# Sixteen heads of causal top-k attention: query tiles of 32 rows from four heads instead of 64 rows from two

### What does this kernel compute?

```python
# x, ctx: (32, 256, 512) float32; 16 heads of 64
def attention(index, memory):            # index = layernorm(x), memory = ctx
    q, k, v = (einsum of index / memory / memory with Wq / Wk / Wv, per head)
    scores = einsum('bhtd,bhsd->bhts', q, k) * 64 ** -0.5
    scores = where(tril(ones(256, 256)), scores, -inf)
    thresh = top_k(scores, 25)[0][..., -1:]          # 25 = int(0.1 * 256)
    att = softmax(where(scores >= thresh, scores, -inf))
    out = einsum('bhts,bhsd->bhtd', att, v)          # heads side by side: (b, t, 1024)
    return out @ W_proj + b_proj
x = x + tanh(g_xattn) * attention(layernorm(x), ctx)
x = x + tanh(g_ffn) * fp8_gemm(layernorm(x) in bfloat16)   # 512 by 512, result bfloat16 + bias
```

### Which lines change?

Queries are cut into eight tiles of 32, and a tile holds the same 32 queries of four heads (two pairs). The eight tiles of two pairs are done in two units of four tiles: widths 256, 32, 128 and 160 in the even unit, 224, 64, 192 and 96 in the odd one. In the tile of 32 keys the 25th largest is the 8th smallest, so its scores are negated and one MAX8 finds it. A diagonal block's mask is added by a matmul for each head, and in the odd unit a further one clears the gap behind the narrower tile. Since both units need both pairs, q and k are projected two pairs ahead into four buffers; the product with v runs in even slots for two pairs at once; the head outputs of two pairs are copied and split together. The context's transposes move from slot 5 to slot 4, one v projection from slot 4 to slot 5, and two q/k projections stand in slot 7.

```diff
-S_AT = {3: 0, 0: 256, 1: 320, 2: 448}
-P_AT = {3: 0, 0: 256, 1: 384, 2: 512}
-BANK_AT = {3: 0, 0: 256, 1: 0, 2: 128}
-TILES = (3, 0, 1, 2)
-SIDE = {3: 0, 0: 0, 1: 1, 2: 1}
-S_LEN, P_LEN, BANK0 = 640, 768, 320
-WIDTH = {j: ROWS * (j + 1) for j in TILES}
+
+ROWS = 32
+HALVES = (((7, 0), (3, 4)), ((6, 1), (5, 2)))
+TILES = tuple(a + b for a, b in HALVES)
+WIDTH = {j: ROWS * (j + 1) for j in range(8)}
+SIDE = {7: 0, 0: 0, 3: 1, 4: 1, 6: 0, 1: 0, 5: 1, 2: 1}
+
+
+BANK_AT = {7: 0, 0: 256, 3: 0, 4: 128, 6: 0, 1: 256, 5: 0, 2: 256}
+HALF_LEN = ((288, 288), (320, 352))
+HALF_AT = ((0, 288), (576, 896))
+S_LEN, R_LEN, P_LEN = 1248, 576, 768
+S_AT = {j: HALF_AT[b][h] + BANK_AT[j] for b in range(2) for h in range(2) for j in HALVES[b][h]}
+P_AT = {j: 384 * h + BANK_AT[j] for b in range(2) for h in range(2) for j in HALVES[b][h]}
+R_AT = {7: 0, 3: 256, 4: 384, 6: 0, 1: 224, 5: 288, 2: 480}
+SHORT = 0
...
            ("qk", 3), ("v", 1, 0),
-           ("qk", 4), ("v", 1, 1),
-           ("qk", 5), ("tc", 0), ("tc", 1), ("ft",), ("qk", 6),
+           ("qk", 4), ("tc", 0), ("tc", 1),
+           ("qk", 5), ("v", 1, 1), ("ft",),
            ("fm", 0), ("fm", 1),
-           ("qk", 7)]
+           ("qk", 6), ("qk", 7)]
+V_SLOTS = {0: (0, 0), 1: (0, 1), 3: (1, 0), 5: (1, 1)}
...
-        qk_pair = sb("qk_pair", [P, 2, 2 * T])
+        qk_pair = sb("qk_pair", [P, 4, 2 * T])
         q_pair, k_pair = qk_pair[:, :, 0:T], qk_pair[:, :, T:2 * T]
         v_half = sb("v_half", [P, 2, TT, E])
-        scores = sb("scores", [P, 2, S_LEN])
-        rest = sb("rest", [P, S_LEN])
+        scores = sb("scores", [P, S_LEN])
+        short_neg = sb("short_neg", [P, ROWS])
+        rest = sb("rest", [P, R_LEN])
...
-                nxt = (p + 1) % PAIRS
+                nxt = (p + 2) % PAIRS
...
             def score(it, p):
 
                 u = PAIRS * it + p
-                if not has_unit(it, p + 1) or p == 0:
-                    pe.wait_ge(g_free, g_before(it) if p == 0 else g_count(it, ("qk", p - 1)))
+                b = p % 2
+                if b == 0:
+                    pe.wait_ge(g_free, g_before(it) if p == 0 else g_count(it, ("qk", 5 if p == 6 else p - 1)))
                 if has_unit(it, p - 1):
                     pe.wait_ge(scores_copied, 2 * u)
                 pe.sem_inc(pe_passed, 1)
                 for n in range(2):
                     for half in range(2):
-                        j = TILES[n] if half == 0 else TILES[3 - n]
+                        j = HALVES[b][half][n if (b, half) != (0, 1) else 1 - n]
                         at, w = BANK_AT[j], WIDTH[j]
-                        for h in range(2):
-                            mine, dst = half_of(h), half_of(h ^ SIDE[j])
-                            nc.tensor.matmul(ps_s[half][dst, at:at + w],
-                                             q_pair[mine, p % 2, j * ROWS:(j + 1) * ROWS], k_pair[mine, p % 2, 0:w],
+                        for h in range(4):
+                            mine, group, pair = half_of(h % 2), h ^ SIDE[j], (p - b + h // 2) % 4
+                            nc.tensor.matmul(ps_s[half][group * ROWS:(group + 1) * ROWS, at:at + w],
+                                             q_pair[mine, pair, j * ROWS:(j + 1) * ROWS], k_pair[mine, pair, 0:w],
                                              start=(n == 0), stop=False)
                 for half in range(2):
-                    pair = TILES[2 * half:2 * half + 2]
+                    pair = HALVES[b][half]
                     first, second = ((BANK_AT[j] + WIDTH[j]) // ROWS - 1 for j in pair)
                     blocks = ps_s[half][:].rearrange("p (b s) -> p b s", s=ROWS)
-                    for h in range(2):
-                        mine, dst = half_of(h), half_of(h ^ SIDE[pair[0]])
-                        last = nc.tensor.matmul(blocks[dst, first:second + 1:second - first, :], ident16[mine, mine],
-                                                causal[mine], start=False, stop=True)
+                    at, mask = slice(first, second + 1, second - first), causal[:, 0:2, :]
+                    gap = slice(first + 1, P // ROWS * 2) if b == 1 else None
+                    for h in range(4):
+                        mine, group = half_of(h % 2), h ^ SIDE[pair[0]]
+                        dst, one = blocks[group * ROWS:(group + 1) * ROWS], ident16[mine, h % 2 * HD:h % 2 * HD + ROWS]
+                        if gap:
+                            nc.tensor.matmul(dst[:, gap, :], one, causal[mine, 2:2 + gap.stop - gap.start, :],
+                                             start=False, stop=False)
+                        last = nc.tensor.matmul(dst[:, at, :], one, mask[mine], start=False, stop=True)
...
+                    for chunk, group, t0 in ((0, 0, 0), (0, 1, P), (1, 2, P)):
+                        for h in range(2):
+                            cols = slice((pair % 4) * P + h * HD, (pair % 4) * P + (h + 1) * HD)
+                            c, j = 2 * n + h, 4 if group else 0
+                            one, two = c ^ SIDE[j], c ^ SIDE[j + 2]
+                            probs = bass.AP(prob_t[:].tensor, group * 4 * P + one * ROWS,
+                                            [[12 * P, P], [2 * P + (two - one) * ROWS, 2], [P, 2], [1, ROWS]])
+                            last = nc.tensor.matmul(ps_x[half_of(h), n * T + t0:n * T + t0 + P],
+                                                    v_half[:, pair // 4, chunk, cols], probs,
+                                                    start=(group < 2), stop=(group != 1))
...
+                    if p < 6 and has_unit(it, p + 2):
                         project_qk(it, p)
-                    if has_unit(it, p - 3):
-                        times_v(it, p, 3)
+                    if p == 7 and has_unit(it, 8):
+                        project_qk(it, 6)
+                    if has_unit(it, p - 5):
+                        project_out(it, p, 5)
+                    if p % 2 == 0 and has_unit(it, p - 4):
+                        times_v(it, p, 4)
...
-                        if p == 5:
+                        if p == 4:
                             turn_c(it, 0)
                             turn_c(it, 1)
...
+                    if (b, half) == (0, 0):
+                        nc.scalar.mul(short_neg[:], ps_s[0][:, BANK_AT[SHORT]:BANK_AT[SHORT] + WIDTH[SHORT]], -1.0)
...
+                        if r > 0 and j != SHORT:
                             dve.wait_ge(vec_steps, found[j])
-                        found[j] = step(nc.vector.max(top[:, b, j, 8 * r:8 * r + 8],
-                                                      tile(scores, b, j) if r == 0 else tile(rest, None, j)))
+                        if r == 0 or j != SHORT:
+                            found[j] = step(nc.vector.max(top[:, b, n, 8 * r:8 * r + 8], found_in(r, j)))
+                        elif r == 1:
+
+                            step(nc.vector.max(top[:, b, n, K_TOP - 8:K_TOP], short_neg[:]))
                     if r < ROUNDS - 1:
-                        for j in TILES:
-                            dve.wait_ge(vec_steps, found[j])
-                            found[j] = step(nc.vector.match_replace(
-                                tile(rest, None, j), top[:, b, j, 8 * r:8 * r + 8],
-                                tile(scores, b, j) if r == 0 else tile(rest, None, j), REMOVED))
+                        for n, j in enumerate(TILES[b]):
+                            if j != SHORT:
+                                dve.wait_ge(vec_steps, found[j])
+                                found[j] = step(nc.vector.match_replace(
+                                    rest[:, R_AT[j]:R_AT[j] + WIDTH[j]], top[:, b, n, 8 * r:8 * r + 8],
+                                    found_in(r, j), REMOVED))
                 dve.wait_ge(vec_steps, steps[0])
-                nc.vector.tensor_scalar(thr_bias[:, b, :], top[:, b, :, K_TOP - 1], BIG, None, ALU.mult).then_inc(thr_done, 1)
+                nc.vector.tensor_tensor(thr_bias[:, b, :], top[:, b, :, K_TOP - 1], bigs[:, b, :], ALU.mult
+                                        ).then_inc(thr_done, 1)
```

More of the change, by code:

```diff
@@ L34 @@
 TT = T // P
-ROWS = T // 4
 K_TOP = max(1, int(0.1 * T))
@@ L87, in has_unit, with quads @@
     return not static(it) or 0 <= PAIRS * it + p < UNITS
+def quads(it, p):
+    return PAIRS // 2 * it + p // 2
 def has_batch(it, d):
@@ L249, in split_pairs @@
         def split_pairs(it):
-            return range(0, 5) if static(it) and it == 0 else range(5, PAIRS) if static(it) and it == 1 else ()
+            return ((), (), range(0, 4)) if static(it) and it == 0 else (
+                range(4, 6), range(6, 8), ()) if static(it) and it == 1 else ((), (), ())
         def iterations(eng, body, end, before_loop=None):
@@ L316, in _, with store_pairs @@
                          kern.rearrange("(c p) n -> p c n", p=P)).then_inc(kern_loaded, 16)
+            def store_pairs(pairs):
+                for pair in pairs:
```

(90 more changed lines are left out.)

114 lines of the change are left out of this document (58 added, 56 removed).

### What did one profiled run look like?

The page is one execution under the profiler, slowest core; times in us unless marked ns, Lnnn a source line. Parts: engine busy times, 40 slices in busy tenths (PEclk is TensorE's granted clock), DMA queues, the critical chain, the costliest instruction groups (busy, mean ns, idle before and its releaser), DMA issues.

```text
span 2448.9 us, 68366 instructions
## 1 busy us (share of the span) xinstructions
PE 2250.7 (92%) x19937; PEld 1924.0 (79%) x19968; DVE 2224.9 (91%) x11307; ACT 1724.5 (70%) x5302; POOL 1773.5 (72%) x2767
## 2 busy tenths in 40 slices
PE   6979999999999999999999999999999999999994
PEld 5768878788787888878788787887888888788882
DVE  6998999989999999999999999999999999999994
ACT  5756777776777776767777777776777777777773
POOL 4556777767777777777777777777777777677775
PEclk8999999999999999999999999999999999999996
DMA  4221222222222222222222222222222222222221
GB/s 146 99 100 54 95 89 89 78 97 79 97 88 88 79 96 80 96 80 96 79 90 86 97 79 97 79 88 89 96 80 87 87 89 87 92 84 89 77 79 69
DMA packets 80977, 215.71 MB, mean 88 GB/s; under 512 B 7088, under 2 KB 13872, under 8 KB 80560
## 3 DMA queue, kind: packets, MB, share of 16 engines
q10 hardware_dynamic: 35712, 130.04, 16.1%
q1 hardware_dynamic: 44848, 80.62, 9.8%
HBM read 189.66 MB, written 20.97 MB: 86 GB/s over the span
## 4 chain that ended last, share of the span: by engine, by line
PE 47%; DVE 27%; ACT 10%; issue 8%; POOL 7%; ACTq 1%; DMA 0%; DVEq 0%; POOLq 0%; another core or an unknown queue 0%; SPq 0%
PE ps_g L355 19%; DVE rest L794 12%; DVE top L789 11%; PE ps_g L380 9%; PE ps_y L480 6%; PE ps_x L459 4%; PE ps_s L415 4%; PE ps_t L436 2%; POOL prob L962 2%; DVE bn L803 1%; POOL prob L917 1%; ACT prob L602 1%; ACT prob L613 1%; ACT prob_t L621 1%; PE ps_g L388 1%
## 5 line engine op out<-in xcount | busy, mean ns | idle before, releaser
L789 DVE MAX8 top<-rest 128x8 f32<-128x256 f32 (+3 forms) x3072 | 759.2, 308 | 0.0
L917 POOL TENSOR_SCALAR prob<-prob,row_inv 128x256 f32<-128x256 f32 (+3 forms) x1024 | 412.3, 423 | 477.6 <-DVE row_inv L772 476.1
L794 DVE MATCH_REPLACE8 rest<-top,rest 128x256 f32<-128x256 f32 (+3 forms) x2048 | 609.5, 308 | 0.0
L613 ACT ACTIVATE prob<-prob,max_bias 128x256 f32<-128x256 f32 (+3 forms) x1024 | 428.3, 427 | 224.3 <-POOL prob L962 224.3
L962 POOL TENSOR_TENSOR prob<-scores,prob 128x320 f32<-128x320 f32 x512 | 438.6, 877 | 77.2 <-ACT prob L602 77.1
L566 ACT COPY qk_pair<-ps_g 128x512 f32<-128x512 f32 x256 | 150.3, 587 | 350.8 <-PE ps_g L355 348.5
L480 PE MATMUL ps_y<-w_out,head_hi 128*128 128x512 f32 x1024 | 381.9, 413 | 6.4 <-DVE res L871 4.5
L789 DVE MAX8 top<-scores 128x8 f32<-128x256 f32 (+3 forms) x1024 | 258.8, 312 | 130.9 <-ACT scores L590 127.8
L355 PE MATMUL ps_g<-xt_hi,wq_hi 128*128 128x256 f32 x1024 | 303.3, 296 | 74.2 <-ACT dense L685 34.1
L602 ACT ACTIVATE prob<-scores,thr_bias 128x256 f32<-128x256 f32 (+3 forms) x1024 | 356.9, 430 | 12.7 <-DVE thr_bias L798 12.5
L355 PE MATMUL ps_g<-ct_hi,wk_hi 128*128 128x256 f32 x1024 | 295.5, 289 | 19.8 <-POOL ct_lo L936 19.8
(11 more groups left out here) (106 smaller groups left out, 5747.5 us busy)
## 6 DMA issues: line engine op xcount, KB each, us to landing
w_out<-w_out_kept ACTq DMA_DIRECT2D x248, 512.0 KB, 3.3
x_in<-in_x SPq DMA_DIRECT2D x32, 512.0 KB, 4.1
x_in<-in_ctx SPq DMA_DIRECT2D x32, 512.0 KB, 4.6
res<-in_x SPq DMA_DIRECT2D x32, 512.0 KB, 3.3
out<-res SPq DMA_DIRECT2D x32, 512.0 KB, 2.9
w_out_kept<-w_out SPq DMA_DIRECT2D x8, 512.0 KB, 2.9
w_out_raw<-in_L_xattn_W_proj SPq DMA_DIRECT2D x8, 256.0 KB, 4.1
res<-in_L_xattn_Wq SPq DMA_DIRECT2D x3, 512.0 KB, 6.5
```

The source lines that it names most:

```text
L613: nc.scalar.activation(at, at, ACT.Exp, bias=max_bias[:, b, j:j + 1], scale=SCALE, accum_out=row_sum[:, b, j:j + 1]).then_inc(exp_done, 1)
L789: found[j] = step(nc.vector.max(top[:, b, j, 8 * r:8 * r + 8], tile(scores, b, j) if r == 0 else tile(rest, None, j)))
L794: found[j] = step(nc.vector.match_replace(tile(rest, None, j), top[:, b, j, 8 * r:8 * r + 8], tile(scores, b, j) if r == 0 else tile(rest, ...
L917: return nc.gpsimd.tensor_scalar(out_, in_, a, b, ALU.mult, ALU.mult)
```

### How long did it take before?

| what | before |
|---|---|
| time, median of 3 | 2448.58 us (2444.79 to 2450.67) |
| the profiled execution's own time | 2450.76 us |
| its span | 2448.9 us |
| busy PE (matmul) | 2250.7 us |
| busy DVE | 2224.9 us |
| busy ACT / POOL | 1724.5 / 1773.5 us |
| mean granted TensorE clock | 0.985 of full |
| chain that ended last | PE 47%, DVE 27%, ACT 10%, issue 8%, POOL 7% |

### What was expected?

The prediction took TensorE as the bound: its 2251 us busy plus 156 us for scores and masks gives 2407 us, and some 18 us of waits left gives 2425 us, range 2350 to 2500 us.

### What happened to the run time?

Slower: a run takes 7.9% more time than it did.

| what | before | after |
|---|---|---|
| time, median | 2449.37 us (4 runs) | 2643.71 us (4 runs, 2636.65 to 2648.19) |
| ratio | 1 | 1.0794, 95% interval 1.0765 to 1.0824 |
| the profiled execution's own time / its span | 2450.76 / 2448.9 us | 2648.19 / 2646.4 us |
| busy PE / DVE | 2250.7 / 2224.9 us | 2318.0 / 2013.6 us |
| PE without work (span less busy) | 198.2 us | 328.4 us |

The account below looks back on a forecast made before the run.

Parts of the forecast that it names:

- The work that VectorE loses: VectorE's search: a unit falls from 7.33 to 6.55 us, giving back about 200 us over 256 units.
- Scores and masks in small tiles: On TensorE: 0.76 us a unit grows by 0.61 to 0.91 us, 156 to 233 us in all.
- The holes in it shrink: TensorE's idle gaps get smaller, as VectorE no longer holds it back and the context is transposed a slot earlier.
- some 18 us of waits: TensorE's idle time left after the change, added to 2407 us to give 2425 us.
- The bound moves to TensorE: With VectorE giving back about 200 us and TensorE gaining 156 us, TensorE sets the time, 2407 us before waits.
- The way to the slower side: On TensorE: small tiles cost by the instruction, 2251 plus 233, end at about 2484 us; chance of slower 0.34.

### Why was the prediction wrong?

**The main cause of the outcome.** Beside the tiling, the change reordered TensorE's queue: in slots 3, 5 and 7 of the eight of a batch, a q/k projection now comes right after the transposes of the slot before, and it has to wait until ScalarE has emptied a shared bank. The old order had 1.4 us of output projection in between, and in slot 7, where the bank holds the dense layer's result, the product with v and the scores too. In slot 7 the wait grew from 1.17 to 3.79 us, and the granted clock fell to half for mostly 6.8 us a batch (mean 0.985 before, 0.95 after). With the output projection and the scores put back ahead of the projection in slot 7 alone the kernel took 2507.2 us instead of 2643.7; with the output projection put back in slots 3 and 5 too (below: the order restored), 2454.1 us, beside 2451.3 for the kernel before. The new tiles were kept in both. The old kernel, with its projection moved ahead of the product with v and the scores in slot 7, took 2592.0 us.

**The work that VectorE loses, forecast at 200 us: right.** Its busy time fell by 211 us. But all of it became idle time: VectorE's wait for scores went from 130.9 to 496.8 us over the span, which also holds the time lost elsewhere.

**Scores and masks in small tiles, forecast at 0.61 to 0.91 us more a unit: far too dear.** They take 0.86 us for 0.76. The price kept the old tiles' rate of 4.3 columns a nanosecond, and the new ones ran at 9.0. It stood in the sum with 156 us and measures about 25. With the order restored the product with v, done for two pairs at once, takes 196.4 us where it took 225.3, and TensorE is busy for 2252.2 us in all against 2250.7 before. The 67 us that its busy time grew in the changed kernel are therefore the clock's and not the tiles'.

**"The holes in it shrink": the step that failed.** The prediction named the wait of 1.17 us in slot 7 and took it for smaller, since the context is transposed earlier. It did not ask what TensorE does just before that wait. ScalarE's copy of the dense layer's result, not the context, released it, and the diff took away the work that hid it. TensorE without work went from 198 to 328 us, and the sum had allowed some 18 us of waits on top of its busy time, a term that came from no row. It is 200 us even with the order restored.

**The clock: not in the sum.** By windows over both traces it costs about 81 us, 95 at most, and it is worth at least 68 us by experiment: with 50 unread matmuls in the wait, and the wait as long as it was, the changed kernel took 2575.5 us instead of 2643.7.

**"The bound moves to TensorE": right in kind, and it cuts deeper.** The chain went from 47% to 79% on TensorE. With the order restored VectorE works 207 us less than in the kernel before and the time is the same within 0.4%, since TensorE's busy and idle time are the same. VectorE's share of the chain went from 27% to 4% there, so its work did matter in the old kernel, but what left the chain with it came back as TensorE's queue (76%) and as transfers (9%). The new tiling, with the order restored, brought nothing here. What stays open is whether it would if the weights of the output projection were fetched earlier: in the kernel with the order restored that wait, new with the earlier place, is 56.6 us. It wasn't tried.

**The way to the slower side.** The prediction's rival gave 2484 us by the price of small tiles, without the 18 us of waits that the main sum has. The direction was right and the mechanism wrong: none of the slowdown that the two reorderings remove, 190 us, can come from the tiles, and it is nearly all of the 194 us.

### What carries over to other kernels?

Before moving an instruction group in a full engine's order, look at what stands behind it: work ahead of a wait hides it, and one group of 1.4 us, put ahead of the wait in three slots of each of some 31 batches, was worth 140 us of 2644. A wait on TensorE can be paid twice, once idle and once at half clock, as the one of 3.8 us was here; the granted clock by windows shows it where the slices of the page don't. When two engines are both over 90% busy, taking work from one makes a forecast only after the chain and the idle time of the other have been counted.

### What did the runs show of the hardware?

- Float32 matmuls on tiles of 64 rows and 32 columns overlap more than those of 64 by 64: 32 passes with 4,608 columns (four heads, 576 columns, two passes) ran from 1108.28 to 1108.79 us, 0.51 us, where 16 passes with 2,560 columns took 0.60 us before (1061.78 to 1062.38). That is 9.0 columns a nanosecond against 4.3, and 16 ns an instruction against 37. The Trainium skill, page "TensorEngine Tiling (Array Packing)", section "Tiling Modes", counts 8 tiles of 64x32 and 4 of 64x64 and says that tiles operate independently; the ratio of 2.1 agrees with it.
- TensorE's clock fell after the longer of its waits, and not in every batch. Between 400 and 2300 us the slot-7 wait was 3.76 to 3.82 us in the changed kernel, and the granted clock fell to half at all 24 of them (mean 0.95 over the span). In the old kernel with its projection first it was 3.14 to 3.15 us, and the clock fell at 21 of 24 (0.948). With ScalarE's copies of the dense layer's result ahead of its exponentials it was 2.13 to 2.19 us, and the clock fell at 12 of 24 (0.967). With the output projection alone put first it was 0.95 to 1.71 us, and with the scores first too 0.43 to 0.85 us: the clock fell at none of 26 (0.979 and 0.984). Unread matmuls in the wait of 3.8 us kept it up at all of them (0.984).
- Most falls away from the slot-7 wait followed another one, once in two batches, ahead of the first projection of a batch, for which the profile names no releaser ("issue"). It was 2.26 to 3.14 us before 12 of the 33 falls in the old kernel with its projection first, and 1.83 to 3.18 us before 8 of the 20 with the dense copies earlier. The waits of 1.6 to 1.7 us for ScalarE's copies of the transposed tokens (xt) and context (ct) rarely brought the clock down: with both in every batch it fell twice between 400 and 2300 us in the changed kernel with output projection and scores first in slot 7, both times after an "issue" wait.
